# Weighted one-hots that read their weights from PSUM, ahead of the low digit's one-hot, and small sums of squares in another bank

## The edit

The copy of the weights to SBUF goes; ohw reads them from the PSUM bank of the transposes, and only the high digit is copied (hi_t). The eight ohw stand ahead of ohlb. The transposes of a later tile into the other bank wait for ohw. The sums of squares of the queries go to columns of the bank pM, where x2T and the inner products lie, in place of pT; the transpose into pM and the gelu that reads pM wait for the read of these sums.

```diff
-        t3 = sb("t3", [P, 2, P])
+        hi_t = sb("hi_t", [P, P])
...
-                V.tensor_scalar(q_ss[:, :], pT[:, 384:384 + H], EPS, None, ALU.add).then_inc(F["ss"], 1)
+                V.tensor_scalar(q_ss[:, :], pM[:, 384:384 + H], EPS, None, ALU.add).then_inc(F["ss"], 1)
...
                     dv.wait_ge(S["ohl"], ts)
+                    for n in range(HI):
+                        last = V.scalar_tensor_tensor(ohw[:, n, :], hi_t[:, :], float(n), triples(on)[:, 0:P],
+                                                      ALU.is_equal, ALU.mult)
+                    last.then_inc(S["ohw"], 1)
                     V.tensor_tensor(ohlb[:, :, :], lo_t[:, :].unsqueeze(1).broadcast_to([P, LO, P]),
                                     lo_iota[:, :, :], ALU.is_equal).then_inc(S["ohlb"], 1)
-                    for n in range(HI):
-                        last = V.scalar_tensor_tensor(ohw[:, n, :], t3[:, 1, :], float(n), t3[:, 0, :],
-                                                      ALU.is_equal, ALU.mult)
-                    last.then_inc(S["ohw"], 1)
...
                     pe.wait_ge(F["x2"], t0 + 1)
+                    pe.wait_ge(F["ss"], t0)
                     T.transpose(pM[:, 0:P], x2[k][:, :], ident[:, :]).then_inc(F["x2Tp"], 1)
...
                     else:
-                        pe.wait_ge(S["t3"], ts)
+                        pe.wait_ge(S["ohw"], ts)
...
                     pe.wait_ge(F["ss"], t0)
-                    if sc_on:
-                        pe.wait_ge(S["t3"], ts + 1)
                     for c in range(4):
-                        last = T.matmul(pT[:, 384 + 2 * c:386 + 2 * c], q_sq[:, c, :], half_c[:, :], start=True, stop=True)
+                        last = T.matmul(pM[:, 384 + 2 * c:386 + 2 * c], q_sq[:, c, :], half_c[:, :], start=True, stop=True)
...
                     ac.wait_ge(S["ohlb"], ts)
-                    copy(t3[:, :, :].rearrange("p n t -> p (n t)"), triples(on)[:, 0:2 * P])
+                    ac.wait_ge(S["ohw"], ts)
+                    copy(hi_t[:, :], triples(on)[:, P:2 * P])
                     copy(lo_t[:, :], triples(on)[:, 2 * P:3 * P]).then_inc(S["t3"], 1)
...
                     ac.wait_ge(F["inner"], t0 + 1)
+                    ac.wait_ge(F["ss"], t0 + 1)
                     C.activation(gate[:, ds(t0 - 1, 2), :].rearrange("p t e -> p (t e)"), pM[:, P:3 * P],
                                  ACT.Gelu).then_inc(F["gate"], 1)
```

## What the kernel has to compute

```python
q = (hidden_states @ Wq.T + bq).reshape(b, s, H, QD)
var = jnp.mean((q - mu) ** 2, axis=-1, keepdims=True)
q = (q - mu) / jnp.sqrt(var + 1e-05) * ln_g + ln_b
...
sc0, ix0 = jax.lax.top_k(s0, K)
sc1, ix1 = jax.lax.top_k(s1, K)
cs = (sc0[..., :, None] + sc1[..., None, :]).reshape(b, s, H, K * K)
ci = (ix0[..., :, None] + ix1[..., None, :]).reshape(b, s, H, K * K)
fs, pos = jax.lax.top_k(cs, K)
fi = jnp.take_along_axis(ci, pos, axis=-1)
w = jax.nn.softmax(fs, axis=-1)
inner = jnp.einsum('bsd,bshkd->bshk', hidden_states, expert_down[fi])
act = jax.nn.gelu(inner, approximate=False)
out = jnp.einsum('bshk,bshko->bso', act * w, expert_up[fi])
```

## Where the time went without the edit

| | |
|---|---|
| median of 3 runs | 453.13 us (452.5 to 453.78) |
| the profiled execution's own time | 454.71 us |
| its span | 452.9 us |
| TensorE (PE) busy | 296.9 us, 66% |
| VectorE (DVE) busy | 346.6 us, 77% |
| ScalarE (ACT) busy | 179.3 us, 40% |
| GpSimd (POOL) busy | 284.3 us, 63% |
| chain that ended last, by engine | DVE 52%, PE 19%, POOL 13%, issue 9%, ACT 4% |

### Profiler output for the unedited kernel

One profiled execution on the slowest core, in us unless ns is written; L12 is line 12 of the kernel. 1 busy time (PEld: TensorE's weight loads), 2 busy tenths in 40 slices (PEclk: granted clock), 3 DMA queues, 4 the chain that ended last, 5 costly groups with the idle time before them and its releaser, 6 DMA issues.

```text
span 452.9 us, 8230 instructions
## 1 busy us (share of the span) xinstructions
PE 296.9 (66%) x2641; PEld 225.3 (50%) x2641; DVE 346.6 (77%) x1452; ACT 179.3 (40%) x376; POOL 284.3 (63%) x312
## 2 busy tenths in 40 slices
PE   2377559678867759576858786877787564641462
PEld 2144346455656547555655565555655453531350
DVE  1637230468779998999899987998999889999950
ACT  1012125324625653455355543544364434632330
POOL 4671234539774876687668768876687677855410
PEclk9999996675658879885977587858785866665666
DMA  6110000000000001000100010001000110000111
GB/s 128 42 41 0 1 0 2 0 2 1 1 0 4 10 2 19 4 16 1 17 4 13 0 17 6 12 0 17 6 12 0 19 19 0 14 8 12 18 25 23
DMA packets 25360, 5.86 MB, mean 13 GB/s; under 512 B 19444, under 2 KB 24821, under 8 KB 25334
## 3 DMA queue, kind: packets, MB, share of 16 engines
q1 hardware_dynamic: 23988, 4.10, 5.2%
q0 software_dynamic: 512, 1.05, 0.9%
q10 hardware_dynamic: 834, 0.40, 0.4%
HBM read 3.44 MB, written 2.10 MB: 12 GB/s over the span
## 4 chain that ended last, share of the span: by engine, by line
DVE 52%; PE 19%; POOL 13%; issue 9%; ACT 4%; DMA 2%; DVEq 0%; POOLq 0%
DVE ohw L698 7%; DVE best L606 6%; DVE best L601 5%; POOL keym L383 4%; DVE ohlb L695 3%; DVE key L755 3%; DVE win L735 3%; PE pQ L983 3%; DVE win L633 3%; POOL q_rs L366 2%; DVE keylt L610 2%; DVE q_t L652 2%; PE pS L989 2%; DVE candlt L610 2%; DMA h_all<-tok_dram,ids_sb 2%
## 5 line engine op out<-in xcount | busy, mean ns | idle before, releaser
L938 PE MATMUL pT<-ohl,ohw 128*32 128x64 f32 x1024 | 49.8, 374 | 36.7 <-ACT ohl L1072 18.8
L383 POOL TENSOR_TENSOR keym<-key,keylt 128x1024 f32<-128x1024 f32 x16 | 45.5, 2842 | 37.7 <-DVE keylt L610 37.7
L938 PEld LDWEIGHTS pT<-ohl,ohw 128*32 128x32 f32 x1024 | 44.3, 178 | 41.5 <-DVE ohw L698 38.4
L370 POOL TENSOR_TENSOR q_rn<-q_ss,mhalf_c 128x16 f32<-128x16 f32 x16 | 47.2, 2952 | 8.7 <-DVE q_ss L654 8.7
L366 POOL TENSOR_TENSOR q_rs<-q_ss,mhalf_c 128x8 f32<-128x8 f32 x16 | 33.2, 2074 | 17.4 <-DVE q_ss L648 17.4
L1029 PE MATMUL pS<-kb,q_nT 64*128 64x128 f32 x256 | 28.7, 388 | 19.5 <-DVE q_r L714 18.0
L388 POOL TENSOR_TENSOR q<-q_r,b_sb 128x512 f32<-128x512 f32 x16 | 20.7, 1295 | 32.1 <-DVE q_r L714 32.1
L606 DVE MAX8 best<-keym 128x8 f32<-128x64 f32 x256 | 36.8, 215 | 4.3 <-POOL keym L383 4.3
L698 DVE SCALAR_TENSOR_TENSOR ohw<-t 128x128 f32<-128x128 f32 x128 | 39.3, 374 | 0.0
L1072 ACT ACTIVATE ohl<-ohlb 128x2048 f32<-128x2048 bf16 x16 | 30.5, 1904 | 16.1 <-DVE ohlb L695 16.1
L1029 PEld LDWEIGHTS pS<-kb,q_nT 64*128 64x128 f32 x256 | 25.0, 284 | 23.2 <-issue 19.8
(11 more groups left out here) (189 smaller groups left out, 763.5 us busy)
## 6 DMA issues: line engine op xcount, KB each, us to landing
scratch<-sct SPq DMA_DIRECT2D x64, 16.0 KB, 1.9
wacc<-scratch SPq DMA_DIRECT2D x16, 64.0 KB, 1.8
out_dram<-res SPq DMA_DIRECT2D x16, 64.0 KB, 1.6
wqT_sb<-ffn_wqT_dram ACTq DMA_DIRECT2D x1, 256.0 KB
wx_sb<-wx_dram SPq DMA_DIRECT2D x1, 256.0 KB
h_all<-tok_dram,ids_sb POOLq DMA_INDIRECT x16, 2.6
wout_sb<-woutT_dram SPq DMA_DIRECT2D x1, 256.0 KB
wfxT_sb<-wfxT_dram SPq DMA_DIRECT2D x1, 256.0 KB
```

The source lines that it names most:

```text
L370: G.tensor_tensor(q_rn[:, :], q_ss2[:, :], mhalf_c[:, :], ALU.pow).then_inc(F["rn"], 1)
L383: G.tensor_tensor(keym[:, :, :], key[:, :, :], keylt[:, :, :], ALU.mult).then_inc(S["mask"], 1)
L938: last = T.matmul(pT[32 * j:32 * j + 32, c * GRP * LO:(c + 1) * GRP * LO], ohw[:, :, first:P:P // GRP], ohl[:, :, first:P:P // GRP].rearra ...
```

## Expected

VectorE was taken to bound the middle of the kernel, sharing the stretch behind keylt with GpSimd's keym. 453.1 - 20 + 7.4 (3.4 last two slots, 4 gelu) = 440.5 us, 8 times in 10 between 431 and 450.

## On the chip

Faster: a run takes 1.4% less time than it did.

The changed kernel takes 447.24 us (446.83 to 447.94, 4 runs), against 453.45 us for the kernel before on the same chip: a ratio of 0.986, 95% interval 0.983 to 0.989. It is 6.2 us faster; 12.6 us were forecast. The profiled execution took 446.83 us.

A forecast was written before the change was run, and what follows sets the result against it.

The forecast's parts named there:

- The contention: Behind keylt, ohw with both operands in SBUF waits for keym; reading weights from PSUM it can run beside keym.
- The strongest way to a slower end: ohw still shuts keym out; stretch 5.27 us, 0.3 us longer in 14 slots, about 464 us; slower given 0.11.
- 14 slots at 1.4 us, 20 us: Stretch behind keylt falls from 4.99 to 3.57 us in 14 slots with keym and scatter; keym's maxima start sooner.
- The gelu's wait, 4 us: In every second slot the gelu waits for the squares' sum, holding ACT up 0.5 us in 8 slots.
- The last two slots, 3.4 us: Without keym there, ohl, which the scatter needs, starts behind ohw: 2 x 1.7 us given back.
- The moved sums of squares: Moving the sums of squares was claimed to change nothing on the path by itself.

## Review

### Why the kernel got faster, and why by half of the forecast

The change made the kernel 6.2 us faster (453.45 to 447.24 us), because the weighted one-hots (ohw), with one operand in PSUM, run beside GpSimd's keym: with the weights copied to SBUF again, and all else as changed, it takes 463.57 us. The forecast was 12.6 us. The end of the contention brought 14.8 us in place of 20 us, and a new wait of the gelu cost 6.0 us in place of 4 us.

- **The contention: right.** The prediction read from the trace that ohw with both operands in SBUF waits for keym, and that it would not with one operand in PSUM. Of the 14 slots with both a keym and a scatter, ohw was held in 5 before the change (3.85 to 4.11 us for the eight). In 7 keym came first, ohlb waited (2.74 to 3.39 us), and the 1.70 us of ohw came behind it. In one keym stood behind both (5.44 us), and in the first of them none was held. After the change the eight ohw take 1.66 to 1.67 us in all of these slots, and keym takes 2.35 us in all 16. The Trainium skill, SBUF — State Buffer, "Who interferes with whom", says that an instruction of VectorE with two inputs in SBUF contends with a GpSimd instruction that reads SBUF, and that one with at most one, outside the two-port modes, does not; the trace agrees (3.85 us against 1.66 us).
- **The strongest way to a slower end: not what happened.** It was that ohw shuts keym out all the same, for 464 us. Two operands in SBUF in the new order gave 463.57 us, but there ohw waited for keym rather than keym for ohw, so that the nearness of the two times is luck and not a test of the price.
- **14 slots at 1.4 us, 20 us: this step failed in size; it measured 14.8 us.** Comparing the profiles of the kernel before and of the one whose sums do not hold up the gelu, the six slots k = 1 gained 6.6 us, the seven slots k = 0 gained 6.6 us, and the last list's slot 1.6 us up to its one-hots. The prediction said that the maxima of keym are on the path and start 1.4 us sooner in each slot; they start 1.4 to 1.7 us sooner in 13 of the 14. But it took all that follows to move with them.
  - In the slots k = 1 the next step of VectorE, q_r, needs GpSimd's q_rs. q_rs follows keym, and ohlb, which now runs at keym's end, holds it up (2.62 us; 1.63 us in a slot in which q_rs started 0.1 us ahead of ohlb). It ends 5.0 us behind keylt's end, and it did so before the change (5.0 to 5.1 us). VectorE, which came to q_r at 5.9 to 6.1 us, now comes at 4.5 us and stands 0.51 us. These slots are 1.8 us short of 6 x 1.4 us. With q_r's wait for q_rs taken away (q_r then multiplies with the sums themselves, so that the normalization is left out) they became 3.2 us shorter.
  - In the first slot with a scatter there was no contention to save (22.35 us before, 22.46 us after, in the kernel without the gelu's wait): the one-hots stand behind the read of the sums of squares in VectorE's program, and VectorE waited for TensorE's sums until keym, from 134.37 to 136.72 us, was nearly done. The copies that ohw reads had ended at 132.3 us; the rows of VectorE stand behind this list. This slot is 1.5 us of what is missing.
  - The other six slots k = 0 fell 1.7 us short. Without the wait for q_rs they became only 0.3 us shorter; the cause stays open.
- **The gelu's wait, 4 us: mis-sized; it measured 6.0 us.** With the sums of squares in a bank where the gelu need not wait for them, the kernel takes 441.23 us. The prediction gave 0.5 us to each of 8 slots. Six slots cost 2.1 us together, but the two ahead of the first scatter cost 3.8 us (2.6 and 1.2 us): there VectorE has little to do, and the chain from the gelu over the attention's steps is the path. Of the 2.6 us, 1.7 us are the longer wait of a_smx, a step of the attention (4.43 us in place of 2.76 us); TensorE's last matmuls there took 1.0 us longer, at a granted clock of 0.50 in place of the 0.92 of the kernel before. In two kernels without the wait for q_rs, whose clock was 0.96 to 1.00 from 68 to 74 us, the gelu's wait cost 1.4 us in this stretch (29.45 against 28.10 us).
- **The last two slots, 3.4 us: mis-sized; they cost 2.2 us.** ohl does start behind both one-hots now: from the first one-hot to the first matmul of the scatter it is 4.9 us in both. Before the change it was 3.3 us in the last one, but 3.8 us in the one ahead of it, where ohw took 2.58 us and the scatter waited for it. So part of the 1.7 us was already paid there.
- **The sum.** -14.8 + 6.0 + 2.2 = -6.6 us, against 6.2 us measured; the forecast was -20 + 4 + 3.4 = -12.6 us. The direction and the range of 431 to 450 us hold, the likeliest time of 440.5 us does not.

VectorE in the first slot with a scatter, in the kernel whose sums do not hold up the gelu:

```profile
136.23 0.17 DVE L648 TENSOR_SCALAR q_ss<-pS 128x8 f32<-128x8 f32 x1 [1.95 <-PE pS L996]
136.71 1.67 DVE L696 SCALAR_TENSOR_TENSOR ohw<-hi_t,pT 128x128 f32<-128x128 f32 x8 [0.31 <-issue]
```

The moved sums of squares were not tried without the other edits. But the maxima of keym hang little on when the sums are read: in the six slots k = 1 of the changed kernel the read began 0.1 us ahead of keylt's end in five and 0.7 us behind it in one, and the maxima began 3.4 and 3.5 us behind it.

The order of the change, ohw first, helps beside the PSUM operand, but less. With ohlb first and the weights in PSUM the kernel takes 449.11 us, against 447.24 us: ohlb then races keym for the start, lost in 8 of 14 slots, and there it took 2.45 to 3.40 us. Behind the last list, where two slots have no keym, ohlb first is the better order: 39.6 us to the end, against 43.3 us. ohw first with keym and ohlb first in the last two slots was not run.

### What to carry to other kernels

Where two engines hold each other up, look for an operand that can be read from elsewhere, and put the work that needs no shared access beside the other engine's, ahead of the work that does. Then follow the saved time over the next two or three steps: an engine that comes sooner may stand at an input that comes no sooner (here q_r, for q_rs). The order that pays beside the other engine costs where that engine is idle (here the last two slots). When data moves to a bank that others use, price the waits that this brings where they stand alone, at the start of a pipeline, and not only in its full slots.

### What the runs showed of the hardware

A wait put ahead of an activation stands ahead of its table load too: the load starts only 0.16 us after q_ss has been read (286.70 to 286.86 us; 0.08 to 0.17 us in all 8 slots), where it stood 1.2 to 2.4 us ahead of q_ss in the kernel with the sums in pS.

A wait of 1.7 us went with another 1.0 us of slower matmuls, at TensorE's lower granted clock. In the slot ahead of the first list, the first matmul behind ACT's copy and the matmuls of pB, in the kernel before (start us, us):

```profile
79.57 0.69 PE L889 MATMUL pC<-a_stT,mqk 64*64 64x128 f32 x4 [0.56 <-ACT a_stT L1072]
...
86.71 0.71 PE L923 MATMUL pB<-a_p,a_swT 128*128 128x128 f32 x4 [0.63 <-ACT a_p L1072]
...
87.32 0.66 PE L923 MATMUL pB<-a_p,a_swT 128*128 128x128 f32 x4
```

and in the changed kernel:

```profile
79.80 0.69 PE L889 MATMUL pC<-a_stT,mqk 64*64 64x128 f32 x4 [2.24 <-ACT a_stT L1071]
...
86.94 1.23 PE L923 MATMUL pB<-a_p,a_swT 128*128 128x128 f32 x4 [0.63 <-ACT a_p L1071]
...
88.06 1.17 PE L923 MATMUL pB<-a_p,a_swT 128*128 128x128 f32 x4
```

Stretches of 2 us in the kernel before, and then in the changed kernel (busy us of PE, PEld, DVE, ACT and POOL, then the granted clock, the share and GB/s of DMA):

```profile
78.00:80.00 2.00, 1.44 (x12) 1.19 (x12) 0.69 (x1) 1.08 (x3) 1.27 (x1) 0.88 0.00 0
...
86.00:88.00 2.00, 1.37 (x14) 1.09 (x10) 1.23 (x1) 0.66 (x2) 2.00 (x1) 0.92 0.00 0
```

```profile
78.00:80.00 2.00, 0.20 (x2) 0.23 (x4) 0.55 (x1) 1.64 (x3) 1.26 (x1) 0.50 0.00 0
...
86.00:88.00 2.00, 1.37 (x13) 1.00 (x6) 1.23 (x1) 0.89 (x3) 2.00 (x1) 0.50 0.00 0
```

With 2.24 us of idle time in place of 0.56 us the granted clock was at 0.50, its level of 1.2 GHz, from 78 to 92 us; before, it was at 0.50 from 80 to 86 us and came back to 0.92 for pB. The pB matmuls, which end this stretch, took 2.3 us from the first to the last in place of 1.3 us. That the idle time kept the clock down is not shown. In the kernel with the sums in pS and no wait of q_r for q_rs, TensorE stood 0.86 us ahead of pC, and pB ran at 0.50 there too (82.86 to 85.15 us, 2.3 us); in the kernel with the sums in pS and the low digit first it stood 0.86 us as well, and pB took 1.3 us.
